# Rows of maxima and the output projection in the score banks of an attention cell

### What does this kernel compute?

```python
def reference(...):
    x = x + _L0_attn_ref(_layernorm(x), Wq, bq, Wk, bk, Wv, bv, Wo, bo)
    x = x + _L0_ffn_ref(_layernorm(x), ew, act_w, We, be, Wq, Wk, Wv, Wo, ln_g, ln_b)
    return x

# _L0_attn_ref
q, k, v = (x @ W.T + b for each).reshape(b, s, 16, 8)
w = softmax(einsum('bshd,bzhd->bhsz', q, k) / sqrt(8))
out = einsum('bhsz,bzhd->bshd', w, v).reshape(b, s, 128) @ Wo.T + bo

# _L0_ffn_ref, nodes[-1] = its input, c = 0..5; _mha: softmax attention, 8 heads
q = ew[c, 0] * (nodes[c - 1] @ We[eq] + be[eq])
k = ew[c, 1] * (nodes[snode] @ We[ek] + be[ek])
v = ew[c, 2] * (nodes[snode + nsrc // 2] @ We[ev] + be[ev])
nodes[c] = act_w[c] * _mha(q, k, v, Wq[c], Wk[c], Wv[c], Wo[c]) + q
# the last node is normalised, with gain and shift
```

### What was edited?

Rows of maxima (`mrow`) and both halves of the output projection (`out`) are taken from the ring's list and put on the list of the score banks; a row still comes ahead of its slot's scores, and the halves of the projection stand where the other projections do, between scores 2 and 3 of slot 15 (in paired attention steps the second half is in slot 16). ScalarE copies each half to `node_t` with the scale; GpSimd then adds the residual and raises the new semaphore `node_done`; VectorE's operation that did both is dropped. Transpositions of the norms move from slots 17 and 28 to slots 18 and 29.

```diff
-AT_MROW1, AT_K, AT_Q1, AT_Q, AT_V, AT_OUT, AT_T1, AT_MROW0, AT_T2 = 1, 2, 4, 6, 11, 15, 17, 20, 28
+AT_MROW1, AT_K, AT_Q1, AT_Q, AT_V, AT_OUT, AT_T1, AT_MROW0, AT_T2 = 1, 2, 4, 6, 11, 15, 18, 20, 29
...
-        uses += first_chores(g, n) + tiles[0] + mid_chores(g, n) + tiles[1]
+        uses += tiles[0] + chores(g, n) + tiles[1]
...
+def maximum_rows(g, n):
+    return [("mrow", 1)] * (n == AT_MROW1 and has_b(g)) + [("mrow", 0)] * (n == AT_MROW0 and has_max(g))
...
 def projections(g, n):
...
+    at += [("out", AT_OUT)] * has_out(g)
...
-        uses += scores[:2] + projections(g, n) + scores[2:]
+        uses += maximum_rows(g, n) + scores[:2] + projections(g, n) + scores[2:]
...
# SyncE
-                evacuated(sp, g, pair, ("mrow", hg))
+                sc_emptied(sp, g, pair, ("mrow", hg))
...
-                    evacuated(sp, g, pair, ("out", 0))
+                    hold(sp, s["node_done"], value("out", g, pair, 1))
...
# TensorE
+            def maximum_row(g, pair, use):
+                kind, hg = use
+                done = value("mrow", g, pair, 1 if hg else 1 + has_b(g))
+                pe.wait_ge(s["m_split"], done)
+                bank = sc_claim(pe, g, pair, use)
+                for k in range(NB):
+                    last = pe.matmul(bank[32 * (k // 2):32 * (k // 2) + 3 * GROUP, 128 * (k % 2):128 * (k % 2) + 128],
+                                     msp[:, hg, k].rearrange("p a h -> p (a h)"), identb[:, :], start=True, stop=True)
+                last.then_inc(s["scores_ready"], 1)
...
+                if use == ("out", 0):
+                    pe.wait_ge(s["loaded"], value("loads", g + 1, pair))
+                    pe.wait_ge(s["ctx_done"], value("out", g, pair, 1))
...
+                elif kind == "out":
+                    last = pe.matmul(bank, w_o[:, 0:D], ctx_t[:, (g - 1) % 2, 0, 512 * half:512 * half + 512], start=True, stop=True)
...
-                        evacuated(pe, g, pair, ("out", 0))
+                    pe.wait_ge(s["node_done"], value("out", g, pair, 1))
...
# ScalarE
+            def maximum_row(g, pair, use):
+                bank = sc_filled(act, g, pair, use)
+                act.activation(mrow_sb[0:96 + 3 * GROUP, use[1], :], bank[0:96 + 3 * GROUP, 0:S // 4], ACT.Copy).then_inc(s["exp_done"], 1)
...
+                elif kind == "out":
+                    last = act.activation(node_t[:, 512 * half:512 * half + 512], bank, ACT.Copy, scale=w_o[:, D:D + 1])
...
# GpSimd, after the split of q and ahead of m_split(g, pair, 0, ...)
+                if has_out(g):
+                    sc_emptied(pool, g, pair, ("out", 1))
+                    pool.tensor_tensor(node_t[:, :], node_t[:, :], res_sb[:, :], ALU.add).then_inc(s["node_done"], 1)
...
# VectorE
-                    if n == AT_OUT and has_out(g):
-
-                        region, free = filled(dve, g, pair, ("out", 0))
-                        dve.scalar_tensor_tensor(node_t[:, :], flat(region), w_o[:, D:D + 1], res_sb[:, :],
-                                                 ALU.mult, ALU.add).then_inc(free, 1)
```

More of the change, by code:

```diff
@@ L144, in chores @@
     out = []
-    if n == AT_MROW1 and has_b(g):
-        out.append(("mrow", 1))
-    if n == AT_OUT and has_out(g):
-        out.append(("out", 0))
     if n == AT_T1 and tail(g):
         out.append(("t1", 0))
-    if n == AT_MROW0 and has_max(g):
-        out.append(("mrow", 0))
     if n == AT_T2 and tail(g) == "mid":
@@ L353, in preln_attention_cell @@
             negs_stored negs_loaded mrow_dram mrow_loaded0 mrow_loaded1 parts_stored aug_loaded0 aug_loaded1
-            den_stored den_loaded rden_done rden_stored rden_loaded ctx_done ctx_step q1_stored node_stored loaded x1_loaded
+            den_stored den_loaded rden_done rden_stored rden_loaded ctx_done ctx_step node_done q1_stored node_stored loaded x1_loaded
             tok_stored tok_step var_ready sd_done rstd_done xhat_done xt_stored final_step final_stored""".split()
@@ L815, in chore @@
                 kind, hg = use
[L816 to L830, removed]
-                else:
-                    if kind == "t1":
-                        evacuated(pe, g, pair, ("out", 0))
[L834 to L840, removed]
+                if kind == "t1":
+                    pe.wait_ge(s["node_done"], value("out", g, pair, 1))
+                else:
+                    pe.wait_ge(s["xhat_done"], value("tail", g, pair, 1))
+                region = claim(pe, g, pair, use)
+                for k in range(NB):
+                    src = node_t[:, 128 * k:128 * k + 128] if kind == "t1" else xhat[:, k, :]
+                    last = pe.transpose(region[:, k // 4, 128 * (k % 4):128 * (k % 4) + 128], src, ident[:, :])
+                last.then_inc(s["ring_full"], 1)
             def score(g, pair, n, j):
@@ L889, in body @@
                     for half in range(2):
-                        for use in (first_chores, mid_chores)[half](g, n):
-                            chore(g, pair, use)
-                        if half:
+                        if half == 0:
+                            for use in maximum_rows(g, n):
+                                maximum_row(g, pair, use)
+                        else:
+                            for use in chores(g, n):
+                                chore(g, pair, use)
                             for use in projections(g, n):
@@ L946, in chore @@
                     act.activation(rest_t[:, :], flat(region), ACT.Copy).then_inc(free, 1)
[L947 to L950, removed]
+            def maximum_row(g, pair, use):
+                bank = sc_filled(act, g, pair, use)
+                act.activation(mrow_sb[0:96 + 3 * GROUP, use[1], :], bank[0:96 + 3 * GROUP, 0:S // 4], ACT.Copy).then_inc(s["exp_done"], 1)
             def body(g, pair):
                 for n in range(SLOTS):
-                    for use in first_chores(g, n):
-                        chore(g, pair, use)
+                    for use in maximum_rows(g, n):
+                        maximum_row(g, pair, use)
                     if has_b(g):
@@ L971, in body @@
                             projected(g, pair, use)
-                    for use in mid_chores(g, n):
+                    for use in chores(g, n):
                         chore(g, pair, use)
```

### What did one profiled run look like?

The page is one execution under the profiler, slowest core; times in us unless marked ns, Lnnn a source line. Parts: engine busy times, 40 slices in busy tenths (PEclk is TensorE's granted clock), DMA queues, the critical chain, the costliest instruction groups (busy, mean ns, idle before and its releaser), DMA issues.

```text
span 3224.3 us, 86493 instructions
## 1 busy us (share of the span) xinstructions
PE 3046.5 (94%) x37325; PEld 1190.5 (37%) x37325; DVE 2562.1 (79%) x2466; ACT 2384.1 (74%) x4610; POOL 813.9 (25%) x698
## 2 busy tenths in 40 slices
PE   4899999999999999999999999999999999999984
PEld 3122222223444444444444444444444444443431
DVE  7888888887877888877888877888887878887841
ACT  0078888887777777777777777777777777777783
POOL 1212232223233122222212222212222212223123
PEclk7589999999999999999999999999999999999997
DMA  6322222345343545343445453354444344534211
GB/s 177 101 62 63 71 90 69 92 90 116 94 83 93 103 90 112 93 95 85 91 90 112 98 107 78 81 103 99 107 97 83 93 95 89 112 93 82 58 31 35
DMA packets 166009, 291.11 MB, mean 90 GB/s; under 512 B 36727, under 2 KB 67083, under 8 KB 165478
## 3 DMA queue, kind: packets, MB, share of 16 engines
q1 hardware_dynamic: 165628, 285.59, 39.5%
HBM read 193.17 MB, written 92.31 MB: 89 GB/s over the span
## 4 chain that ended last, share of the span: by engine, by line
PE 81%; DVE 11%; ACT 4%; issue 2%; SPq 1%; DMA 1%; POOL 0%; ACTq 0%; POOLq 0%; DVEq 0%
PE acc L879 25%; PE sc L848 25%; PE ring L859 22%; DVE mx L1260 9%; PE sc L811 5%; ACT probs L967 3%; PE sc L808 2%; PE ring L829 2%; PE ring L839 0%; ACT ctx_t L999 0%; SPq L498 0%; DVE xhat L1237 0%; SPq L609 0%; DMA xt<-rest_t 0%; DVE stats L1216 0%
## 5 line engine op out<-in xcount | busy, mean ns | idle before, releaser
L1260 DVE TENSOR_REDUCE mx<-ring 128x1 f32<-128x1024 f32 x2048 | 2425.5, 1219 | 507.4 <-PE ring L859 499.8
L967 ACT ACTIVATE probs<-sc 128x512 f32<-128x512 f32 x4096 | 2155.6, 602 | 573.9 <-PE sc L848 569.1
L859 PE MATMUL ring<-k_aug,q_aug 96*32 96x512 bf16 (+1 forms) x13696 | 1560.1, 382 | 60.3 <-DVE mx L1260 46.5
L848 PE MATMUL sc<-q_aug,k_aug 99*32 99x512 bf16 (+1 forms) x13696 | 1527.4, 381 | 28.2 <-ACT probs L967 19.2
L879 PE MATMUL acc<-probs,v_sb 128*32 128x512 f32 x8192 | 1071.9, 595 | 3.8 <-ACT ctx_t L999 3.7
L848 PEld LDWEIGHTS sc<-q_aug,k_aug 99*32 99x32 bf16 (+1 forms) x13696 | 418.5, 95 | 899.3 <-ACT probs L967 539.7
L859 PEld LDWEIGHTS ring<-k_aug,q_aug 96*32 96x32 bf16 (+1 forms) x13696 | 411.3, 96 | 639.1 <-DVE mx L1260 344.6
L879 PEld LDWEIGHTS acc<-probs,v_sb 128*32 128x32 f32 x8192 | 236.4, 110 | 230.7 <-issue 72.8
L439 POOL CAST msp<-mx 128x32 bf16<-128x32 f32 x64 | 13.5, 211 | 1201.8 <-DVE mx L1260 1201.8
L1042 POOL TENSOR_TENSOR ctx_t<-ctx_t,rden_b 128x2048 f32<-128x2048 f32 x32 | 145.8, 4555 | 673.5 <-DMA rden_b<-rdens 673.5
L985 ACT ACTIVATE q<-sc,w_a 128x512 f32<-128x512 f32 x110 | 75.6, 687 | 45.4 <-PE sc L811 43.9
(11 more groups left out here) (114 smaller groups left out, 930.4 us busy)
## 6 DMA issues: line engine op xcount, KB each, us to landing
k_aug<-parts_k SPq DMA_DIRECT2D x300, 128.0 KB
q_aug<-parts_q SPq DMA_DIRECT2D x300, 128.0 KB
parts_k<-ksp SPq DMA_DIRECT2D x32, 768.0 KB, 4.5
parts_q<-qsp SPq DMA_DIRECT2D x32, 768.0 KB, 3.6
xv<-xt SPq DMA_DIRECT2D x32, 512.0 KB, 5.4
res_sb<-resid SPq DMA_DIRECT2D x32, 512.0 KB, 6.6
rden_b<-rdens SPq DMA_DIRECT2D x256, 64.0 KB, 2.3
xk<-xt SPq DMA_DIRECT2D x31, 512.0 KB, 3.7
```

What stands on the lines that cost most here:

```text
L848: last = pe.matmul(bank[m, :], k_aug[rows, g % 2, h, 128 * kc + m.start:128 * kc + m.stop], q_aug[rows, g % 2, h, 512 * qh:512 * qh + 512] ...
L859: last = pe.matmul(region[m, half, :], q_aug[rows, par, h, 128 * qb + m.start:128 * qb + m.stop], k_aug[rows, par, h, 512 * half:512 * hal ...
L967: act.activation(probs[:, n % PRING, score_head(g, j), :], bank, ACT.Exp).then_inc(s["exp_done"], 1)
L1260: dve.tensor_reduce(mx[:, u // 32, u % 32 // 4, h:h + 1], region, AX.XY, ALU.max).then_inc(free, 1)
```

### How fast was the old version?

| | before |
|---|---|
| time, median of 3 runs | 3227.87 us (3226.01 to 3229.38) |
| profiled execution, its own time | 3226.82 us |
| its span | 3224.3 us |
| TensorE (PE) busy | 3046.5 us (94%) |
| VectorE (DVE) busy | 2562.1 us (79%) |
| ScalarE (ACT) busy | 2384.1 us (74%) |
| GpSimd (POOL) busy | 813.9 us (25%) |
| chain that ended last | PE 81%; DVE 11%; ACT 4%; issue 2%; the rest 2% |
| DVE maximum L1260, 2048 times | 2425.5 us busy, mean 1219 ns; idle before it 507.4 us, of that 499.8 us for PE L859 |
| ACT exponential L967, 4096 times | 2155.6 us busy, mean 602 ns; idle before it 573.9 us, of that 569.1 us for PE L848 |
| PE maximum scores L859, 13696 times | 1560.1 us busy; idle before it 60.3 us, of that 46.5 us for DVE L1260 |
| PE scores L848, 13696 times | 1527.4 us busy; idle before it 28.2 us, of that 19.2 us for ACT L967 |
| DVE output L1246, 32 times | 41.1 us busy, mean 1284 ns |
| ACT copy of a row of maxima L949, 64 times | 384 ns each |

### Did it help?

Change in run time: -0.98%.

The changed kernel takes 3196.92 us (median; 3194.21 to 3204.7) beside 3228.62 us for the kernel before (its median with a fourth run added): a ratio of 0.9902, 95% interval 0.9888 to 0.9915, or 31.7 us less. The profiled execution has a span of 3197.0 us, 27.3 us less than before; the trace accounts for this second number.

What follows compares the result with a forecast made beforehand. The prediction took TensorE, 94% busy, to bound the kernel, so the change could only fill gaps between matmuls. Its terms, 25 + 3 - 5 = 23 us gained, gave 3205 us, range 3190 to 3224.

Steps and rivals of the forecast that it cites:

- The step of the prediction that named the gap: At rows of maxima, the next maximum matmul starts after 0.81 us instead of 0.22 us, a loss of about 0.6 us.
- that half of the sentence: At a row of maxima, ScalarE's copy of 0.38 us holds the other of the two ring regions.
- 3 from the projection: At the output projection in attention steps, where the chain runs through VectorE afterwards, some 3 us saved in all.
- The rows' term: At the 64 rows of maxima, at most 38 us to gain; a third returns as bank waits, leaving about 25 us.
- the losses: Later norm transposition delays residual loads, about 2.6 us once; the last step's addition costs about 2 us more; 5 summed.
- little slack: In a slot, ScalarE's four exponentials of about 0.52 us fill most of 2.6 us, so a third of the gap returns.
- The way to slower: In most steps ScalarE, with two more copies, stalls the scores by 1 us: about 3250 us; chance of slower 0.09.

### Why was the prediction right, and which of its terms were not?

**Main cause.** The kernel became faster (0.9902) because the rows of maxima left the two-region ring. A region is claimed in a fixed order, so with a row between two maxima both maxima fall on the same region, and TensorE must wait for the reduction of 1.22 us just ahead instead of the one before it. With the rows alone in the score banks, and the projection left in the ring, the kernel took 3194.9 us (0.9887), and the two slots with a row, of the 32 in a step, went from 3.31 us to 2.72 us, where a plain slot takes 2.61 us. With an empty turn of the ring put back beside each row the slots went back to 3.30 us and the kernel to 3235.64 us (1.0016). In the trace of the changed kernel 26.3 of 27.3 us were gained in the 20 cell steps between 1040 us and the output projection near the end.

**The step of the prediction that named the gap was right.** It said that a row in the ring costs TensorE 0.6 us, because the region comes free only behind a VectorE reduction, and that the change could only fill gaps, as it removes no matmul. It also said that ScalarE's copy holds the other region; that copy had ended 0.12 us before the reduction, and the empty turn, with a copy of 0.16 us in place of 0.38 us, left the gap as it was, so that half of the sentence does not matter. Perfetto Trace Analysis of the Trainium skill, section Optimization Strategy, says that the same gap repeating on the engine that should be saturated can mean that there is too little PSUM for the next tile; this trace agrees, as the gap of 0.6 us went when the row no longer took one of the two regions.

**The sum came near partly by luck.** The prediction was 3205 us (3190 to 3224), 23 us gained: 25 from the rows, 3 from the projection, 5 lost. The runs gained 31.7 us, the profiled execution 27.3 us. Read slot by slot from that trace, the cell's slots with a row gained 28 us, slot 0 3 us, attention steps 4 us (half by the rows, half by the projection); waits for the residual load took back 6.7 us and the last step 1.8 us; the rest, under 1 us, is scattered. The rows' term and the losses were both set too small, and slot 0 was not in the sum.

**Two sizes in the rows' term were off, and balanced.** The prediction let a third of the gap come back as waits for a bank, since ScalarE had "little slack". Nothing came back: the remaining 0.11 us per row is the row's own matmuls, and all waits of score matmuls for ScalarE grew from 19.2 to 23.0 us. The slack was in the numbers that it quoted: four exponentials take 2.06 us of a 2.6 us slot and leave 0.5 us, and the row's copy puts off the next exponential by 0.28 us. With the row copied twice the slots grew by 0.14 us only. On the other side the prediction counted all 64 rows. In the paired attention steps (the first seven) a slot with a row, 2.60 us, had hardly a gap to lose: it takes 2.57 us after the change, and the slot behind the later row 2.45 us in place of 2.62 us. About 46 rows in cell steps at 0.59 us give 27 us; the forecast was 25 us.

**The projection brought nothing that shows in the time, and the prediction said little.** Its slot in a cell step takes 4.64 us before and 4.63 us after, and with the projection alone moved the kernel took 3229.77 us (0.9995, 0.9985 to 1.0006). VectorE is 37 us less busy for it (2562.1 to 2524.9 us), but it waits for TensorE in that slot anyway: 0.68 us ahead of its scale and add before the change, 1.67 us ahead of the reduction that follows there after it. The projection's turn of the ring had cost nothing either, because its own matmuls take 1.9 us and the reduction ahead ends meanwhile. The 3 us forecast for the attention steps are there in part: the two slots that share the projection take 6.26 us in place of 6.71 us, 2.3 us in all, too little to show beside the losses below. Perfetto Trace Analysis of the Trainium skill, section Optimizing Scalar/DVE Operations, warns that moving work between GpSimd and VectorE might not help, as they share an SBUF read port; here the reductions that ran beside an addition of 2.37 us took as long as all others (median 1.22 us; they read PSUM, so they do not put that port to the test), and the move gained nothing because neither engine set the end.

**The losses were right in kind, and one was too small.** For the norm's transposition one slot later the prediction set 2.6 us, once. TensorE waited for the residual load in four places, 7.0 us in all, after 0.3 us before: there was little spare time in the other steps either, because that load is issued behind the transposition, and the three on the chain between 440 and 1060 us took 7.1 to 10.3 us to land. It varies from run to run: 1.7, 3.5 and 11.9 us in the three other kernels with the late slot, 1.1 us with the slots put back. That the slot alone is the cause was not tried by itself. The last step cost 1.8 us more from its output matmul to the end (26.9 to 28.7 us), where 2 us were forecast: its transposition waits 3.2 us for GpSimd's addition, where it waited 1.4 us for VectorE.

**The way to slower did not come.** ScalarE was feared to stall the scores by 1 us in most steps for want of gaps to catch up in; a cell step is 1.29 us shorter.

### What carries over to other kernels?

A buffer ring that is claimed in a fixed order is paid for in turns, not in bytes or busy time: one small tile among large ones makes its neighbours share a buffer, and the producer waits for a consumer that has slack on average. A turn costs only where the producer is back before that consumer is done: the small rows cost 0.59 us each, the projection, with 1.9 us of matmuls of its own, nothing. Give a rare small tile its turn in the ring whose consumer would read it anyway and has room within the slot, and read that room from the starts of the consumer's instructions in such a slot and from how long the tile holds its buffer. Moving work off an engine is worth nothing where its wait does not end last: VectorE, busy 79% of the time, lost 37 us of work, and the time stayed.

### What was not expected of the hardware?

ScalarE's exponentials of 128x512 last 603 ns each in the page, but two in a row take 1.09 us and four 2.06 us: each starts about 0.49 us after the one before it (0.52 us is the mean of the four, the last one's end included), their spans overlap, and the sum of the durations (2.41 us) overstates how full the engine is. A copy of 12x4 values from a bank took 0.16 us, one of 108x256 values 0.38 us. On GpSimd an addition in place of 128x1024 f32 took 2.37 us, against 1.28 us for VectorE's scale and add out of the ring; TensorE waited for it in one place, in the last step.
